# A long one-core network: new searches in the top-p attentions, and reworked expert layers and state-space scan

**Profile.** How to read it: one execution, slowest core, us unless ns; L and a number is a source line. 1 busy time by engine, 2 the same in 40 slices (tenths; PEclk the granted TensorE clock), 3 DMA queues, 4 the chain that set the end, 5 groups by cost and what they waited for, 6 DMA issues and landing times. The chain is left out here.

```text
span 7593.5 us, 86895 instructions
## 1 busy us (share of the span) xinstructions
PE 6124.2 (81%) x31121; PEld 3850.5 (51%) x31121; DVE 4203.0 (55%) x10452; ACT 2694.9 (35%) x3446; POOL 86.5 (1%) x124
## 2 busy tenths in 40 slices
PE   5777768888778587679997999884588969899898
PEld 3665657777777586212223333681133344399723
DVE  5999599999999623691003443214888833400122
ACT  4555577777776300003542222102233320000132
POOL 0000000000000000000000000000000000000000
PEclk8889978889899788677996999896677778999799
DMA  0000133334334265100000000460000000098300
GB/s 14 1 1 1 48 100 120 125 123 128 122 118 128 71 201 179 45 1 1 1 1 24 0 0 0 138 220 0 0 0 0 0 13 0 15 294 278 131 0 11
DMA packets 100300, 503.69 MB, mean 66 GB/s; under 512 B 13721, under 2 KB 15850, under 8 KB 65275
## 3 DMA queue, kind: packets, MB, share of 16 engines
q1 hardware_dynamic: 97330, 493.75, 19.9%
q10 hardware_dynamic: 2648, 5.95, 0.2%
HBM read 493.30 MB, written 2.10 MB: 65 GB/s over the span
## 5 line engine op out<-in xcount | busy, mean ns | idle before, releaser
L649 PE MATMUL b0a_acc<-b_a,b0a_probT 128*128 128x128 f32 x4096 | 628.2, 304 | 376.6 <-ACT b0a_probT L730 376.6
L649 PEld LDWEIGHTS b0a_acc<-b_a,b0a_probT 128*128 128x128 f32 x4096 | 571.5, 216 | 404.0 <-ACT b0a_probT L730 404.0
L601 PE MATMUL b0a_lg<-b0q_kT,b0q_qT 64*128 64x512 f32 x1024 | 294.3, 693 | 174.0 <-DVE b0a_p L783 117.5
L1611 PE MATMUL g2s_y_ps<-g2s_hc,net_ident 128*128 128x512 f32 x512 | 365.2, 865 | 62.5 <-DVE g2s_hc L1682 62.5
L730 ACT ACTIVATE b0a_probT<-b0a_tr 128x512 f32<-128x512 f32 x512 | 287.6, 592 | 342.4 <-PE b0a_tr L611 340.4
L1404 ACT ACTIVATE f1e_prob<-f1e_score 128x1024 f32<-128x1024 f32 (+2 forms) x288 | 274.2, 952 | 305.7 <-PE f1e_score L1370 305.7
L611 PE MATMUL b0a_tr<-net_ident,b0a_kept 128*128 128x128 f32 x2048 | 345.9, 303 | 21.9 <-DVEq L946 21.9
L708 ACT ACTIVATE b0a_trash<-b0a_p,b0a_minus 128x4096 bf16<-128x4096 f32 x96 | 356.1, 3709 | 3.1
L705 ACT ACTIVATE b0a_trash<-b0a_p,b0a_minus 128x4096 bf16<-128x4096 f32 x96 | 355.6, 3704 | 1.2
L688 ACT ACTIVATE b0a_p<-b0a_p,b0a_small 128x4096 f32<-128x4096 f32 x64 | 236.8, 3700 | 328.2 <-DVE b0a_small L786 328.2
L1208 DVE TENSOR_TENSOR f1w_act_out<-f1w_act_out,f1w_gt 128x512 f32<-128x512 f32 (+1 forms) x192 | 131.8, 686 | 374.7 <-ACT f1w_act_out L1190 374.7
(11 more groups left out here) (565 smaller groups left out, 11261.7 us busy)
## 6 DMA issues: line engine op xcount, KB each, us to landing
b0a_slot_t<-in_adj_t SPq DMA_DIRECT2D x256, 512.0 KB, 3.9
b0a_slot_n<-in_adj_n SPq DMA_DIRECT2D x128, 512.0 KB, 4.6
g1a_slot<-in_adj_t SPq DMA_DIRECT2D x64, 1024.0 KB, 5.1
g2g_slot<-in_adj_t SPq DMA_DIRECT2D x64, 1024.0 KB, 5.1
g3a_slot<-in_adj_n SPq DMA_DIRECT2D x64, 1024.0 KB, 5.0
g3c_slot<-in_adj_t SPq DMA_DIRECT2D x64, 1024.0 KB, 5.1
net_x<-in_x SPq DMA_DIRECT2D x2, 2048.0 KB
f1q_cos<-in_cos SPq DMA_DIRECT2D x1, 2048.0 KB
```

The lines of the kernel that those rows point to most:

```text
L601: last = pe.matmul(lg[g % 2][:, h, :], qT[r, t * P:(t + 1) * P], kT[r, g * CH:(g + 1) * CH], start=True, stop=True)
L649: last = pe.matmul(acc[t % AB][:, :], probT[:, n * P:(n + 1) * P], xa[:, n, :], start=n == 0, stop=n == NT - 1)
L1611: last = pe.matmul(y_ps[d][:, c * CH:(c + 1) * CH], ident, hc[m % 2][:, c * CH:(c + 1) * CH], start=n == 0, stop=n == S - 1)
```

**Starting point.**

- median of 3 runs: 7575.79 us (7548.22 to 7590.66)
- the profiled execution: 7595.26 us, its span 7593.5 us
- busy: TensorE, VectorE, ScalarE: 6124.2 (81%), 4203.0 (55%), 2694.9 (35%)
- first attention, 190 to 760 us of the span: VectorE busy 523.33 of 570, TensorE 424.01, ScalarE 300.26
- a tile of the first attention: 23.5 us (VectorE's mask starts at 517.20, the next at 540.75)
- second attention, 960 to 2560 us: VectorE busy 1491.98 of 1600, TensorE 1261.29, ScalarE 1108.33, granted clock 0.88
- a tile of the second attention: 50.5 us
- 3700 to 4300 us (experts, layer 1): TensorE busy 540.77 of 600, VectorE 119.47, ScalarE 228.37, clock 0.90
- 5400 to 5900 us (scan): TensorE busy 451.49 of 500, VectorE 449.72, ScalarE 189.65, clock 0.73
- 7300 to 7593 us (experts, layer 3): TensorE busy 265.12 of 293, clock 0.93

**Reference program.**

```python
# top-p attention, run for two steps on q, k of 64 channels
probs = softmax(q @ k.T)                         # 4096 x 4096
idx = argsort(-probs); sp = take_along_axis(probs, idx)
cs = cumsum(sp)
keep_sorted = cs - sp < 0.9                      # smallest set that holds 0.9
A = probs * mask;  A = A / A.sum(-1)

# mixture of 8 experts, top 2 gates w: silu(x W1) * (x W3), 341 hidden units (layer 1);
# relu(x W1 + b1), 256 hidden units (layer 3); out = sum over e of w[e] * (hidden_e @ W2[e])

# selective scan: 256 channels, 16 states, 4096 steps (L)
dA = exp(dt[:, :, None] * A); dBu = dt[:, :, None] * B[:, None, :] * u[:, :, None]
h = dA * h + dBu;  y = h @ C
```

**Patch.** In both attentions VectorE takes the top 8 of wider spans: 28 of at most 147 values instead of 64 of 64 in the second, 22 of at most 192 instead of 32 of 128 in the first. It then bisects 4 times instead of 7 (second) or 2 instead of 6 (first) from a nearer start, and takes the next 24 values instead of 8 in the first attention. Where the bisection ends too low, the search takes the top 24 of all candidates. The three trial thresholds of the second attention are no longer set by the sign of the measured mass but by an exponential function of it, whose constants stand in the code. The tests for doubt are one instruction with an accumulator; the fallback `whole_rows` stays.

In the expert layers the gates go to DRAM once and come back by a broadcasting DMA for each hidden tile, six ahead; layer 1's 341 units are padded to 352 and the tiles run across experts (22 of 128 rows instead of 24). The second matmul has the hidden units as its stationary side and gives nodes in the partitions, so that VectorE adds straight to `x` and the transposes of `add_T` go away. Loops are unrolled, with three buffers for each stage.

In the scan dt*u is made and transposed once (`turn_products`). For each unit TensorE makes dBu in PSUM by 8 products of 128 columns with diagonal matrices of B, which ScalarE writes; C comes by a broadcasting DMA. VectorE keeps the scan, the copy of the state and the product with C.

```diff
-    CHUNK, TOP, MORE = (64, 8, 3) if E else (128, 8, 1)
+    TOP, MORE, PART = 8, 3, 4
+    if E:
+        spans = [(q * CH * 2 + at, q * CH * 2 + min(at + 147, CH * 2)) for q in range(PART) for at in range(0, CH * 2, 147)]
+    else:
+        spans = [(at, min(at + 192, N)) for at in range(0, N, 192)]
...
-    START = -4.5 if E else -4.0
-    STEPS = (0.9, 0.5, 0.27, 0.15, 0.085, 0.045, 0.025) if E else (2.0, 1.03, 0.53, 0.28, 0.15, 0.08)
+    START = -4.31 if E else -3.5
+    STEPS = (0.25, 0.13, 0.06, 0.03) if E else (1.0, 0.5)
...
-                    chain.step(act.activation(verdict[:, s, k:k + 1], signs[:, s:s + 1], ACT.Sign,
-                                              scale=trial[:, s, k:k + 1], bias=offset[:, s:s + 1]))
-                    chain.step(act.activation(log_trial[:, s:s + 1], verdict[:, s, k:k + 1], ACT.Identity,
-                                              scale=float(evals[k]),
-                                              bias=log_trial[:, s:s + 1] if k else begin[:, 1:2]))
+                    chain.step(act.activation(below[:, at], signs[:, at], ACT.Identity, scale=minus[:, at],
+                                              bias=offset[:, at]))
+                    if k == 0:
+                        act.wait_ge(inverted, t + 1)
+                    chain.step(act.activation(rest[:, s, k:k + 1], below[:, at], ACT.Copy, scale=inverse[:, at]))
+                    chain.step(act.activation(step_up[:, at], rest[:, s, k:k + 1], ACT.Exp, scale=-0.5 * evals[k][1]))
+                    chain.step(act.activation(log_trial[:, at], step_up[:, at], ACT.Identity, scale=evals[k][0],
+                                              bias=log_trial[:, at] if k else begin[:, 1:2]))
...
-                    for c in range(GROUPS):
-                        last = dve.max(cand[t % CB][:, c, :], w[:, c * CHUNK:(c + 1) * CHUNK])
+                    for c, (a, b) in enumerate(spans):
+                        last = dve.max(cand[t % CB][:, c, :], w[:, a:b])
...
+                    chain.step(dve.scalar_tensor_tensor(T[s], thru[:, 0:1], ND[s], T[s], ALU.is_ge, ALU.add))
+                    chain.step(dve.scalar_tensor_tensor(thru[:, 0:1], thru[:, 0:1], ND[s], thru[:, 0:1],
+                                                        ALU.is_lt, ALU.mult))
...
-                    chain.step(dve.tensor_tensor(AUX[s], MASS[s], ND[s], ALU.is_lt))
-                    chain.step(dve.scalar_tensor_tensor(AUX[s], OVER[s], ND[s], AUX[s], ALU.is_ge, ALU.max))
-                    chain.step(dve.scalar_tensor_tensor(AUX[s], LEAST[s], EDGE[s], AUX[s], ALU.is_ge, ALU.max))
...
+                    chain.step(dve.scalar_tensor_tensor(unsure[:, :], LEFT[s], 1.0, RIGHT[s], ALU.mult, ALU.is_ge,
+                                                        accum_out=flag[:, 0:1]))
...
+    UP, ACTS, UNITS, SHARES, BEHIND = 3, 3, 3, 6, 2
...
+                    for e, a, b in tiles[g % M][0]:
+                        cols = shares[e:e + 1, g // M * CH:(g // M + 1) * CH]
+                        sp.dma_start(share[g % SHARES][a:b, :], cols.to_broadcast([b - a, CH])).then_inc(share_loaded[g % SHARES], 16)
...
-                        if h == 0:
-                            pe.matmul(bc[:, :], sel[0:E, e * P:(e + 1) * P], wT[:, cols],
-                                      start=True, stop=True).then_inc(share_ps, 1)
...
-                    return pe.matmul(acc[0][:, :], wout[0:m, n * C:(n + 1) * C], unit[n % 2][0:m, :],
-                                     start=n == 0, stop=bout is None and n == M - 1).then_inc(unit_used, 1)
+                    for j in range(TPC):
+                        last = pe.matmul(acc[i % 2][:, j, :], unit[g % UNITS][0:m, j * P:(j + 1) * P],
+                                         wout[0:m, n * C:(n + 1) * C], start=n == 0 and j == 0,
+                                         stop=bout is None and n == M - 1 and j == TPC - 1)
...
+                def add(i):
+                    dve.wait_ge(acc_ready, i + 1)
+                    s = slice(i * TPC, (i + 1) * TPC)
+                    dve.tensor_tensor(x[:, s, :], x[:, s, :], acc[i % 2][:, :, :], ALU.add).then_inc(acc_taken, 1)
...
+def turn_products(nc, name, dtuT, bT, dt, u, w_b, ident):
...
+                    dve.tensor_tensor(dtu[n % 2][:, :], dt[d][:, s], u[d][:, s], ALU.mult).then_inc(made, 1)
...
+                        last = pe.transpose(banks[n % 4][:, j * P:(j + 1) * P], dtu[n % 2][:, j * P:(j + 1) * P], ident)
...
+                        last = pe.matmul(b_ps[:, t, :], u[d][:, t * P:(t + 1) * P], w_b[:, d * 16:(d + 1) * 16],
+                                         start=d == 0, stop=d == 1)
...
+                    sp.dma_start(cb[k % CS][:, :], c_rows[n:n + 1, i * LC:(i + 1) * LC].to_broadcast([P, LC]))\
+                      .then_inc(c_loaded[k % CS], 16)
...
-                            last = pe.matmul(to[:, c * CH:(c + 1) * CH], sel[:, n * P:(n + 1) * P],
-                                             of[:, bass.ds(i * LC + c * CH, CH)], start=True, stop=True)
...
+                    for j in range(TB):
+                        last = pe.matmul(dbu[g % 2][:, j * P:(j + 1) * P], dtuT[:, d, i * TB + j, :],
+                                         diag[k % 2][:, j, :], start=True, stop=True)
...
+                        last = act.activation(diag[k % 2][:, j, :], ident, ACT.Copy, scale=bT[:, i * TB + j, n:n + 1])
...
-                                dve.tensor_tensor(dbu[:, :], dtu[s][d][:, :], bb[n % 2][:, :],
-                                                  ALU.mult).then_inc(dbu_ready, 1)
...
-                    top_p_attention(nc, "b0a1", qT, kT, a1, a0, ident, fine, (1.2, 0.6, 0.9),
+                    top_p_attention(nc, "b0a1", qT, kT, a1, a0, ident, fine, ((5.163, 8.74, -1.85), (3.283, 10.68, -1.07), (2.581, 12.62, -0.70)),
...
-            experts(nc, "f1w", fT, wT, sel, w1, w3, None, w2, None, outT, (128, 128, 85), ACT.Silu)
-            add_T(nc, "f1x", x, outT, ident)
+            transpose_gates(nc, "f1v", w, wT, d["shares1"], ident)
+            experts(nc, "f1w", x, fT, wT, d["shares1"], hidden_tiles(352, 128), w1, w3, None, w2, None, ACT.Silu)
```

More of the change, by code:

```diff
@@ L766, in _ @@
                         pool.memset(trial[:, s, 0:1], exp(START))
-                    pool.memset(begin[:, :], START).then_inc(counted, 1)
+                    for k in range(E):
+                        pool.memset(begin[:, 2 + k:3 + k], sum(c for a, b, c in evals[:k + 1]))
+                    pool.memset(begin[:, 0:2], START).then_inc(counted, 1)
             @block.vector
@@ L808, in find_below, with invert_sum @@
                                                         accum_out=UNDER[s]))
[L809 to L811 removed]
+                    chain.step(dve.scalar_tensor_tensor(BOTH[s], SUM[s].to_broadcast([P, 2]), TOP_P - 1.0,
+                                                        UNDER[s].to_broadcast([P, 2]), ALU.mult, ALU.add))
+                    for c, (a, b) in enumerate(spans):
+                        last = dve.max(cand[t % CB][:, c, :], w[:, a:b])
                     chain.step(last)
+                def invert_sum(t):
+                    dve.wait_ge(exp_ready, t + 1)
+                    dve.reciprocal(inverse[:, t % 4:t % 4 + 1], SUM[t % 4]).then_inc(inverted, 1)
                 def bisect(t):
@@ L978, in _ @@
                 dve.memset(flag[:, :], 0.0)
+                for s in range(4):
+                    dve.memset(LIMIT[s], TOP + 1.0 if E else 0.0)
                 dve.memset(before[:, :], 0.0)
@@ L1115, in _, with experts @@
                     act.wait_ge(turned, k + 1)
[L1116 to L1124, removed]
+                    act.activation(wT[:, k * CH:(k + 1) * CH], banks[k][:, :], ACT.Copy).then_inc(copied, 1)
+            @block.sync
+            def _(sp):
+                sp.wait_ge(copied, NCH)
+                sp.dma_start(shares, wT[:, :]).then_inc(stored, 16)
+                sp.wait_ge(stored, 16)
+def experts(nc, name, x, xT, wT, shares, tiles, win, wgate, bias, wout, bout, func):
     M = len(tiles)
+    UP, ACTS, UNITS, SHARES, BEHIND = 3, 3, 3, 6, 2
+    total = NCH * M
     with Stage(nc, name) as st:
[L1127 to L1136, removed]
+        act_out = [st.sb(f"act_out{s}", [P, CH]) for s in range(ACTS)]
+        unit = [st.sb(f"unit{s}", [P, CH]) for s in range(UNITS)]
+        share = [st.sb(f"share{s}", [P, CH]) for s in range(SHARES)]
+        up = [st.ps(f"up{s}", [P, CH]) for s in range(UP)]
+        gt = [st.ps(f"gt{s}", [P, CH]) for s in range(UP if wgate is not None else 0)]
+        acc = [st.ps(f"acc{s}", [P, TPC, C]) for s in range(2)]
+        share_loaded = [st.sem(f"share_loaded{s}") for s in range(SHARES)]
         up_ready = st.sem("up_ready")
@@ L1143, in experts, with rows, _ @@
         step = st.sem("step")
+        def rows(g):
+            spans, at = tiles[g % M]
+            return at, spans[-1][2]
         with nc.Block() as block:
+            @block.sync
+            def _(sp):
```

(148 more changed lines are left out.)

337 lines of the change are left out of this document (140 added, 197 removed).

**Estimate beforehand.** It took VectorE to bound the first attention and TensorE the second attention's period and the scan. Savings of 105 + 125 + 140 + 170 + 115 = 655 us gave 6920, plus 20: 6940 us, range 6770 to 7180.

**Effect.** The edit saved 9.4% of the run time.

The kernel after took 6851.35 us in the median of 4 runs (6848.6 to 6887.35), against 7574.41 before (7548.22 to 7590.66): a ratio of 0.9059, 95% interval 0.902 to 0.9099. The profiled execution has a span of 6851.7 us, 741.8 less than the profiled one before.

A forecast was written before the change was run, and what follows sets the result against it.

The forecast's parts named there:

- 655 us of savings: Whole kernel: 105 first attention, 125 second attention, 140 scan, 170 experts of layer 1, 115 experts of layer 3.
- The 20 us for stores and cold starts: Whole kernel: 20 us added to the 6920 us left after the savings, giving 6940.
- the twelfth of its tiles: Experts, layer 1: a twelfth of the tiles falls away, about 50 us of the 170 us expected there.
- The feared limit: Experts, layer 3: lesser risk that gate broadcasts, 256 KB for each 2 us tile, can't keep up; no size given.
- the term for TensorE: Scan: additions 2.85 us (about 2 at full clock) plus eight products 1.95: 4.0 to 4.4 us a unit, TensorE-bound.
- the ring: Second attention: TensorE's products, next logits, two quarters taken by VectorE, next release: 46.5 us instead of 50.5, 32 x 4 saved.
- The fallback: Attention searches: each tile with doubtful rows needs 25 passes over 4096 values, about 150 us; six such tiles make 7840 us.

**Why the prediction was right, and where its steps missed.**

The forecast was 6940 us with a range of 6770 to 7180, faster with a chance of 0.93. The measured 6851.35 us lies in the range, 89 us under the forecast. The prediction added up 655 us of savings and gave back 20; the medians differ by 723.06 us and the two profiled spans by 741.8. The main cause of the outcome is work taken from the engine that limits in the expert layers (TensorE, 331.5 us won) and in the scan (VectorE, 212.6 us won): with the old expert layers put back alone their two stretches took 328.4 us more, and with one product put back on VectorE in each unit of the scan it took 131.5 us more. The searches in the two attentions won 166. Two terms were far off in opposite directions, the scan by 72.6 us too little and the second attention by 67.1 too much; that they nearly cancel in the total is luck. The 20 us for stores and cold starts can't be told apart: no unchanged stretch is longer by more than 0.6 us, and the stores lie inside stretches that won.

**Expert layers: direction right, size too small.** The prediction took 170 us for layer 1 and 115 for layer 3, by removing the gate-spreading matmuls (73.6 and 76.1 us of TensorE), a twelfth of layer 1's tiles, the waits and the closing transposes. Measured: 188.5 and 143.0, and putting the old expert layers back cost 184.9 and 143.5 us in those stretches. TensorE paces both. In layer 1 its products fell from 210.2 + 207.2 + 204.9 + 73.6 = 695.9 us to 185.5 + 181.7 + 180.2 = 547.4, which is 148.5; the rest are waits and the transposes. The mis-sized term of layer 1 is the twelfth of its tiles, taken at about 50 us: the three products of the tiles fell by 74.9, as their records also got shorter (for the first one 622 to 598 ns on average) while the granted clock went from 0.96 to 0.99. In layer 3 even the unchanged first matmul of the same 128 tiles got shorter, 143.9 to 133.5 us, while the granted clock went from 0.92 to 0.98 over the stage; the prediction had kept the old durations. The feared limit, that the DMAs which spread the gates (256 KB each) can't keep up, did not bind: with up to six in flight the median one landed in 3.1 us in layer 1 and 3.4 in layer 3, VectorE waited 29.0 us in all for them in layer 3, and TensorE was idle for 0.0 us before its second matmuls there.

**Scan: direction right, the limit and the size wrong.** The prediction had TensorE as the limit at 4.0 to 4.4 us a unit and 140 us won after 15 for turning dt*u. Measured: 3.60 us a unit between starts, 225.0 us won in the scan and 12.4 paid before it. The step that failed is the term for TensorE: the additions were taken at 2 us or, at the old low clock, 2.85, and the eight dBu products at 1.95, and these busy times were added. In the new scan TensorE starts a set of dBu products 1.79 us before the additions that follow, and these 1.72 us before the next set: 3.51 us in all, at a clock of 0.98. That is just under the 3.60 us of VectorE (scan, copy of the state, product with C), as forecast for it, and VectorE sets the pace: its scans start every 3.60 us except where the blocks of 1024 steps change hands, with no gap between its instructions, and TensorE, held up there, follows at 3.50 us a unit until it has caught up. Both are nearly full, TensorE busy 436.95 and VectorE 433.08 of 450 us. The larger part of the gain is the product taken from VectorE: with one product of the same size put back, the scan took 131.5 us more. The remaining 93.5 us belong to the rest of what was replaced, the spreading by matmuls with ScalarE's copies and dt*u on GpSimd; no run takes these apart, but the traces show where the time lay. About 50 of it came at the three changes of block, which cost about 51 us over the usual units in the old scan, 13 in the new one, and under 1 with the product put back; two usual units took 10.0 us in the old scan and 9.5 with the product put back. In the old trace VectorE waited 72.2 us before its dBu product, 61.9 of it for ScalarE's copies of the spread rows, the longest 13.9 us, at a change of block. About 12 us more, also there, were VectorE instructions stretched while GpSimd multiplied dt by u: the medians of its dBu products and scans were 1.225 and 2.351 us but the means 1.272 and 2.397, over 128 of each.

**Second attention: half of the forecast, since half of the stage was not looked at.** The prediction took one tile of the first half and found that a ring of releases through TensorE (its products, the next logits, VectorE's eviction of them, then TensorE again) would set 46.5 us instead of 50.5, and multiplied the 4 us by 32. That multiplication is the step that failed. In the first half the ring was right: the tile at the same place took 46.9 us, and the tiles there came every 46.2 to 47.8. But the second half, where the products for the adjacency matrix's diagonal move to the late parts of a tile, stood at about 51 us before the change and stayed there. The ring was already its limit: TensorE waited 3.5 and 0.9 us inside a tile before the change, and 3.1 and 1.3 after it, because ScalarE releases the transposed chunks in three groups with measuring blocks of about 10 us between them, and VectorE with its shorter search could only wait longer for the logits (at most 2.7 us a tile there before, 12.6 after). 57.9 us came instead of 125. Two runs show it: with three bisection rounds a tile put back, the stage took 1649.5 us instead of 1649.6 and VectorE's wait shrank from 261.0 to 181.6 us; with the same products in another order, the diagonal ones early in both halves, the second half fell to 46 to 47 us and the stage to 1572.5, 77 us less.

**First attention: right.** 20 us a tile and 105 us in all were forecast; 108.1 were measured up to its end, and 99.5 to 103.3 in the profiles of the four runs that left this stage as it is after the change. Its masks come every 20.2 us (105.6 to 732.6 in 31 steps). VectorE stays its fullest engine, busy 664.63 of 724 us before and 568.09 of 628 after. No run puts the old search back here, so that VectorE's shorter work is the cause rests on these traces.

**The fallback: a risk that did not come.** No tile was doubtful with the wider spans and fewer rounds, so the estimated 150 us for each such tile were never paid. That the fitted constants hold for other inputs was not tried.

**Not foreseen: 27.5 us are no effect of the change.** The causal attention, between the top-p attentions and the experts of layer 1, has the same code in both kernels and took 578.1 us before and 550.6 after. In the profiles of the four runs made from the kernel after it took 578.0, 577.9, 577.7 and 567.1, so the long time comes back with the rest of the change in place. The difference is the time for which TensorE's clock stays at its lower level (1.2 of 2.4 GHz) after the stage begins, although TensorE is busy without a gap: its records run at the low level for about 76 us before the change, 16 after it, and 76, 76, 74 and 51 in the four runs, and four records that take 1.13 us at the higher level take 2.08 at the lower, so 60 us more at the lower level cost about 60 x (1 - 1.13 / 2.08) = 27 us. The fences below show stretches of two runs (stretch, us, busy and instructions of TensorE, its weight loads, VectorE, ScalarE, GpSimd, then clock, DMA share, GB/s); the first kernel has seven bisection rounds in the second attention, the second the old expert layers, and neither touches this stage:

```profile
3290.00:3340.00 50.00, 50.00 (x142) 12.32 (x140) 4.13 (x6) 12.93 (x17) 5.62 (x14) 0.50 0.00 0
3340.00:3390.00 50.00, 50.00 (x180) 11.44 (x178) 2.75 (x4) 19.97 (x22) 3.27 (x8) 0.77 0.00 1
3390.00:3490.00 100.00, 100.00 (x424) 23.69 (x424) 4.13 (x6) 50.44 (x53) 4.90 (x12) 1.00 0.00 1
```

```profile
3290.00:3340.00 50.00, 50.00 (x142) 12.07 (x140) 4.13 (x6) 13.79 (x19) 5.96 (x15) 0.50 0.00 0
3340.00:3390.00 50.00, 50.00 (x224) 12.37 (x220) 2.75 (x4) 25.09 (x27) 3.43 (x9) 1.00 0.00 1
```

In the kernel after the clock rose within 20 us of the stage's start: of the two groups below, of the same work, the first is at the lower level and the second at the higher (1.19 us here, and 1.13 for the same work some us later).

```profile
3285.50 2.08 PE L1414 MATMUL f1e_score<-f1a_qa,f1a_ka 33*128 33x512 f32 x4
...
3295.82 1.19 PE L1414 MATMUL f1e_score<-f1a_qa,f1a_ka 33*128 33x512 f32 x4
```

The Trainium skill, in TensorE: Matmul & The Clock Gate, section "Seeing it yourself", warns that the gate's trace events can be unreliable, and that the gate has been seen stuck at a low rate for 50 us and more. Here the durations of the matmuls themselves (2.08 and 1.13 to 1.19 us for the same four records) confirm the low clock, for about 16 us in one execution and 51 to 76 in the five others.

What stays open: why the old scan was granted a clock of only 0.73 with TensorE busy 632 of 706 us. Idle time alone is not the reason, since with VectorE's product put back into the new scan TensorE idled 20% of the stretch and was granted 0.97.

**What to carry to other kernels.**

Before multiplying a tile's saving by the number of tiles, look at a tile of each kind in the stage: here the tiles whose heavy products stand late instead of early were already bound by the ring of releases, and got nothing. When the busiest engine is relieved, price the chain of releases that goes around all engines, not the next busiest engine's sum, and place heavy parts where that ring has slack. And compare the unchanged stages of two profiles first: the 27.5 us that they showed here belong in the range of a forecast, not in the explanation of the change.

**What the runs showed of the hardware.**

- VectorE's scan of 1024 steps took 2.34 us with dBu in PSUM, and 2.35 with it in SBUF (medians): moving that operand to PSUM cost nothing here.
- Float32 additions of 512 columns took 0.599 us a record in the new scan and 0.865 in the old one, with the same operands; the granted clock was 0.97 and 0.73.
- VectorE instructions that read two tensors from SBUF were held up beside a GpSimd product. In the old scan a dBu product took at most 3.368 us and a scan at most 4.310, the minima being 1.216 and 2.350; all three long ones of each kind run beside one of the GpSimd products of 3.32 to 3.34 us, which took 2.34 us before VectorE's first unit (times in ns, minimum, median, maximum, then first and last start):

```profile
L1672 DVE TENSOR_TENSOR g2s_dbu<-g2s_dtu,g2s_bb x128: 1216/1225/3368, 5402.4 to 6097.8; 128x1024 f32<-128x1024 f32 x128
L1677 DVE TENSOR_TENSOR_SCAN g2s_h<-g2s_dA,g2s_state,g2s_dbu x128: 2350/2351/4310, 5403.6 to 6099.0; 128x1024 f32<-128x1024 f32 x128
```

The Trainium skill, in SBUF — State Buffer, section "SBUF: two separate sides", states that VectorE and GpSimd share one pair of ports, which one of them holds for a whole instruction while the other waits, and names VectorE instructions with two SBUF inputs among those that need it. This trace fits that: the longest are about 2 us over the median, less than the length of a GpSimd product. In the new scan, without GpSimd, the scan's maximum is 2.348 us.
